# Row maxima rounded by a one-element maximum, GpSimd's norm columns moved, and a feed-forward front taken tile by tile

## What was changed

Four parts. First, the bf16 rounding of the row maxima becomes a `tensor_reduce` with a maximum over one element instead of a `tensor_copy`; the value is the same. Second, GpSimd does its first-norm columns or the bias addition ahead of the second norm's columns in each turn, and VectorE does the first-norm moments of odd turns ahead of the division. Third, the last turn is divided into its two tiles with PSUM banks of their own from the weighing to the residual; ScalarE copies their transposed attention; for the last two turns the largest normalised value comes from each row's highest and lowest residual, mean and deviation, and the normalised values themselves are written after it. Fourth, `UP` takes chunks 2 to 7 in twelve pieces of two chunks instead of four pieces of two and four of four, and GpSimd, not VectorE, rounds chunks 3 and 4.

```diff
@@ -48,10 +48,10 @@
     NT = tokens // P
     NH = 2 * NCH
 
-    UP = [(0, 1, 0), (1, 1, 0)] + [(0, 2, m) for m in range(1, MC)] + [(f, n, m) for f, n in ((2, 2), (4, 4)) for m in range(MC)]
-    BY_DVE = 5
-    UP_BANK = [0, 1, 2, 4, 6, 0, 2, 4, 6, 0, 4, 0, 4]
-    UP_FREE = [0, 0, 0, 0, 0, 2, 3, 4, 5, 7, 9, 10, 11]
+    UP = [(0, 1, 0), (1, 1, 0)] + [(0, 2, m) for m in range(1, MC)] + [(f, 2, m) for f in (2, 4, 6) for m in range(MC)]
+    BY_DVE = 3
+    UP_BANK = [0, 1] + [2 * (k % 4) for k in range(1, len(UP) - 1)]
+    UP_FREE = [0, 0, 0, 0, 0] + [k - 3 for k in range(5, len(UP))]
     UNITS = [(0, 0, 2), (0, 2, 2)] + [(c, 0, TPC) for c in range(1, NCH - 1)] + [(NCH - 1, 0, 2), (NCH - 1, 2, 2)]
 
     with ExitStack() as ctx:
@@ -98,7 +98,8 @@
         stats2, mv2 = sb("stats2", [P, 4, 6]), sb("mv2", [P, NT, 2])
         var2, rstd2 = sb("var2", [P, NT]), sb("rstd2", [P, NT])
         gelu_gap = sb("gelu_gap", [1, 1])
-        amax, amax1, amax_all = sb("amax", [P, NH]), sb("amax1", [P, 1]), sb("amax_all", [P, 1])
+        amax, amax1, amax_all = sb("amax", [P, NH + 2]), sb("amax1", [P, 1]), sb("amax_all", [P, 1])
+        highest, lowest, above, below, farthest = (sb(n, [P, 4]) for n in ("highest", "lowest", "above", "below", "farthest"))
         hmax, hmax1, hmax_all = sb("hmax", [P, len(UP)]), sb("hmax1", [P, 1]), sb("hmax_all", [P, 1])
         sx, inv_x, s1 = sb("sx", [P, 1]), sb("inv_x", [P, 1]), sb("s1", [P, 1])
         sh, inv_h, s2 = sb("sh", [P, 1]), sb("inv_h", [P, 1]), sb("s2", [P, 1])
@@ -165,6 +166,7 @@
             sem("raw_stats2"), sem("stats2_ready"), sem("eps2_added"), sem("rstd2_ready"), sem("xn2_ready"))
         amax_ready, amax_rows, amax_bc, scale_step = sem("amax_ready"), sem("amax_rows"), sem("amax_bc"), sem("scale_step")
         x_scaled = sem("x_scaled")
+        extremes_found = sem("extremes_found")
 
         last_xn2_ready, xnT_psum, xnT_copied, z_dve, z_act, z_pool, q_dve, q_pool = (
             sem("last_xn2_ready"), sem("xnT_psum"), sem("xnT_copied"), sem("z_dve"), sem("z_act"), sem("z_pool"),
@@ -385,17 +387,24 @@
                                           skip_group_check=True)
                 mm.then_inc(wo_done, 1)
 
+            def spread(column, b, rows):
+                nc.tensor.matmul(bank[b][:, 0:P], column[:, 0:1].broadcast_to((P, P)), id_sb, start=True, stop=True,
+                                 skip_group_check=True).then_inc(rows, 1)
+
+            def spread_x():
+                pe.wait_ge(amax_ready, 1)
+                pe.wait_ge(attT_copied, NH)
+                spread(amax1, 5, amax_rows)
+
             def turn_xn2(c):
-                if c == NCH - 1:
-                    pe.wait_ge(last_xn2_ready, 1)
-                else:
-                    pe.wait_ge(xn2_ready, TPC * (c + 1))
+                pe.wait_ge(xn2_ready, min(TPC * (c + 1), NT - 2))
                 if c == 0:
                     pe.wait_ge(v_placed, 2 * NCH)
                 wait(pe, xnT_copied, c)
                 for t in range(TPC):
                     if c * TPC + t == NT - 2:
-                        pe.wait_ge(last_xn2_ready, 2)
+                        spread_x()
+                        pe.wait_ge(last_xn2_ready, 1)
                     mm = nc.tensor.transpose(bank[4][:, t * P:(t + 1) * P], xn2[:, c * TPC + t, :], id_sb)
                 mm.then_inc(xnT_psum, 1)
 
@@ -451,26 +460,46 @@
                         values(c, 4, 1)
                 elif i > NH - 4:
                     turn_xn2(turned_early(i) + 1)
-            weigh(NH - 1)
+            def weigh_last(t, b):
+                if t == 0:
+                    pe.wait_ge(exp_done, 2 * NH)
+                    pe.wait_ge(att_ready, NH - 1)
+                for j in range(PAIRS):
+                    for e in range(2):
+                        mm = nc.tensor.matmul(bank[b][e * SEQ:(e + 1) * SEQ, j * VC:(j + 1) * VC],
+                                              probs[(NH - 1) % 2][:, j // 2, j % 2, t, e, :],
+                                              v_blk[(NCH - 1) % 3][:, HB + 2 * t + e, j, :],
+                                              start=True, stop=True, skip_group_check=True)
+                mm.then_inc(pv_done, 1)
+
+            def turn_att_last(t, b):
+                pe.wait_ge(att_ready, NH + t)
+                nc.tensor.transpose(bank[b][:, 0:P], att[(NH - 1) % 2][:, t, :], id_sb).then_inc(attT_psum, 1)
+
+            def combine_last(t, b):
+                pe.wait_ge(attT_copied, NH + t)
+                if t == 0:
+                    pe.wait_ge(res_ready, NH - 1)
+                nc.tensor.matmul(bank[b][:, P:2 * P], attT[(NH - 1) % 2][:, t, :], w_o, start=True, stop=True,
+                                 skip_group_check=True).then_inc(wo_done, 1)
+
+            weigh_last(0, 6)
+            weigh_last(1, 0)
+            turn_att_last(0, 5)
+            turn_att_last(1, 1)
+            combine_last(0, 7)
+            combine_last(1, 2)
             turn_xn2(NCH - 2)
-            turn_att(NH - 1)
-            combine(NH - 1)
-
-            def spread(column, b, rows):
-                nc.tensor.matmul(bank[b][:, 0:P], column[:, 0:1].broadcast_to((P, P)), id_sb, start=True, stop=True,
-                                 skip_group_check=True).then_inc(rows, 1)
 
             turn_xn2(NCH - 1)
-            pe.wait_ge(amax_ready, 1)
-            pe.wait_ge(attT_copied, NH)
-            spread(amax1, 5, amax_rows)
             pe.wait_ge(weights_quantized, 2)
-            pe.wait_ge(xnT_copied, NCH)
             pe.wait_ge(amax_bc, 1)
-            pe.wait_ge(res_ready, NH)
+            pe.wait_ge(res_ready, NH + 1)
 
             def up(k):
                 first, count, m = UP[k]
+                if UP_BANK[k] == 4:
+                    pe.wait_ge(xnT_copied, NCH)
                 pe.wait_ge(q_dve, min(first + count, BY_DVE))
                 wait(pe, q_pool, first + count - BY_DVE)
                 wait(pe, h_ready, UP_FREE[k])
@@ -564,7 +593,8 @@
 
             def copy_xnT(c):
                 act.wait_ge(xnT_psum, c + 1)
-                act.wait_ge(scale_step, 2 * c + 2)
+                if c < NCH - 1:
+                    act.wait_ge(scale_step, 2 * c + 2)
                 nc.scalar.activation(flat_tiles(xn2, c), bank[4], ACT.Copy).then_inc(xnT_copied, 1)
 
             for i in range(NH):
@@ -594,6 +624,15 @@
                     normalise((i + 4) // 2, (2, 3) if i else range(TPC))
                 if i > 1:
                     normalise2(i - 2)
+            def turn_att_last(t, b):
+                act.wait_ge(attT_psum, NH + t)
+                if t == 0:
+                    act.wait_ge(wo_done, NH - 2)
+                nc.scalar.activation(attT[(NH - 1) % 2][:, t, :], bank[b][:, 0:P], ACT.Copy).then_inc(attT_copied, 1)
+
+            turn_att_last(0, 5)
+            turn_att_last(1, 1)
+            normalise2(NH - 2)
             copy_xnT(NCH - 2)
 
             def gelu(k):
@@ -670,7 +709,7 @@
                 tiles = slice(2 * i, 2 * i + 2)
                 pool.wait_ge(stats2_ready, 2 * i + 2)
                 nc.gpsimd.tensor_scalar(var2[:, tiles], mv2[:, tiles, 1], EPS, None, ALU.add).then_inc(eps2_added, 1)
-                pool.wait_ge(eps2_added, 2 * i + 1 if i < NH - 1 else 2 * NH - 2)
+                pool.wait_ge(eps2_added, 2 * i + 1)
                 nc.gpsimd.tensor_tensor(rstd2[:, tiles], var2[:, tiles], neg_half[:, 0:2], ALU.pow).then_inc(rstd2_ready, 1)
 
             def moments2_of(i):
@@ -692,13 +731,13 @@
                 if c < NCH:
                     rope(n, c)
                 pool.wait_ge(split_done, i + 1)
-                if i > 1:
-                    moments2_of(i - 2)
                 if i % 2 == 1 and (i + 5) // 2 < NCH:
                     moments_of((i + 5) // 2)
                 elif i % 2 == 0:
                     add_bias(i // 2)
-            rstd2_of(NH - 2)
+                if i > 1:
+                    moments2_of(i - 2)
+            moments2_of(NH - 2)
             rstd2_of(NH - 1)
 
             def scale_x(c):
@@ -712,13 +751,14 @@
 
             pool.wait_ge(scale_step, NH + 2)
             pool.wait_ge(q_dve, 1)
-            for c in range(2, BY_DVE + 1):
+            scale_x(2)
+            scale_x(3)
+            round_x(3)
+            for c in (4, 6):
                 scale_x(c)
-            round_x(BY_DVE)
-            scale_x(BY_DVE + 1)
-            scale_x(BY_DVE + 2)
-            round_x(BY_DVE + 1)
-            round_x(BY_DVE + 2)
+                scale_x(c + 1)
+                round_x(c)
+                round_x(c + 1)
 
 
         @block.vector
@@ -758,7 +798,7 @@
                                             X, ALU.max, negate=True).then_inc(max_done, 1)
                 dve.wait_ge(max_done, 2 * i + 2)
                 wait(dve, mT_psum, i - 1)
-                nc.vector.tensor_copy(nmx_parts[i % 2][:, :, 0:8], nmx[i % 2][:, :, :]).then_inc(hi_done, 1)
```

(81 more changed lines are left out.)

## The program it belongs to

```python
def _quant_per_tensor(x):
    scale = jnp.maximum(jnp.max(jnp.abs(x)), MIN_RANGE) / QP      # QP = 127
    return (_ste_round(x / scale), scale)

def _qlinear(x2d, w, b):
    xq, sx = _quant_per_tensor(x2d)
    wq, sw = _quant_per_tensor(w)
    return (jnp.matmul(xq, wq.T) + b[None, :]) * (sw * sx)

x = x + cross_attention(_layernorm(x), ctx, ctx, Wq, bq, Wk, bk, Wv, bv, Wo, bo)   # softmax(q k^T / sqrt(8)) v, with RoPE
h = jax.nn.gelu(_qlinear(_layernorm(x).reshape(-1, 128), w1, b1), approximate=False)
x = x + _qlinear(h, w2, b2)
```

## Where the time went without the edit

| what | value |
|---|---|
| median of 3 runs | 205.54 us (204.82 to 206.09) |
| the profiled execution | 205.01 us, its span 203.2 us |
| busy share of the span: VectorE, TensorE, ScalarE, GpSimd | 83%, 78%, 64%, 48% |
| rounding of the maxima, line 761 | 16 times, mean 531 ns |
| scale for the feed-forward's input known (line 907 ends) | 157.85 us |
| maxima of `hidden` taken from, to (line 924) | 160.47 to 181.09 us |
| end of the last residual (line 963) | 201.02 us |

### One profiled run, no edit

How to read it: one execution, slowest core, us unless ns; L and a number is a source line. 1 busy time by engine, 2 the same in 40 slices (tenths; PEclk the granted TensorE clock), 3 DMA queues, 4 the chain that set the end, 5 groups by cost and what they waited for, 6 DMA issues and landing times. The chain is left out here.

```text
span 203.2 us, 8179 instructions
## 1 busy us (share of the span) xinstructions
PE 158.9 (78%) x3459; PEld 110.2 (54%) x3460; DVE 167.9 (83%) x400; ACT 130.2 (64%) x188; POOL 98.3 (48%) x154
## 2 busy tenths in 40 slices
PE   0686679998899999999989999989853557356953
PEld 0244456776677767767767677667731212024751
DVE  6369657889999999998998899995955797988995
ACT  8529375395577666747757737735732897909990
POOL 8389641684765855857758448304211690000000
PEclk9999999999999999999999999999996586955698
DMA  5994721011011010010110110100000000000255
GB/s 167 288 329 167 212 94 46 16 44 56 3 55 52 6 56 29 29 42 29 42 42 16 56 45 16 60 3 3 3 0 0 2 0 0 0 0 29 78 154 155
DMA packets 13172, 12.32 MB, mean 61 GB/s; under 512 B 1488, under 2 KB 9680, under 8 KB 13136
## 3 DMA queue, kind: packets, MB, share of 16 engines
q1 hardware_dynamic: 13136, 11.81, 18.0%
HBM read 5.51 MB, written 2.10 MB: 37 GB/s over the span
## 5 line engine op out<-in xcount | busy, mean ns | idle before, releaser
L756 DVE TENSOR_REDUCE nmx<-banks 128x16 f32<-128x1024 f32 x32 | 37.7, 1219 | 9.8 <-PE banks L320 9.8
L579 ACT ACTIVATE hidden<-banks 128x1024 f32<-128x1024 f32 x32 | 31.0, 1021 | 11.1 <-PE banks L352 11.1
L366 PEld LDWEIGHTS banks<-v_blk,hidden 128*64 128x64 f32 x1024 | 31.2, 138 | 6.0 <-issue 5.8
L366 PE MATMUL banks<-v_blk,hidden 128*64 128x18 f32 x1024 | 32.7, 212 | 0.0
L333 PE MATMUL banks<-hidden,rows_k 32*64 32x128 f32 x1024 | 22.4, 280 | 4.3 <-DVE nmx L756 3.5
L672 POOL TENSOR_SCALAR var<-mv 128x2 f32<-128x2 f32 x16 | 3.6, 223 | 44.4 <-DVE mv L794 44.4
L320 PE MATMUL banks<-hidden,rows_q 32*64 32x256 f32 x512 | 18.9, 387 | 3.0 <-ACT hidden L579 1.7
L924 DVE TENSOR_REDUCE hmax<-hidden 128x1 f32<-128x1024 f32 (+2 forms) x13 | 18.3, 1453 | 2.5 <-ACT hidden L602 2.5
L333 PEld LDWEIGHTS banks<-hidden,rows_k 32*64 32x64 f32 x1024 | 15.1, 131 | 8.1 <-issue 5.1
L575 ACT ACTIVATE mT<-banks 128x128 bf16<-128x128 f32 x16 | 4.4, 278 | 22.8 <-PE banks L344 22.8
L621 ACT ACTIVATE hidden<-hidden,magic_sb,inv_h 128x2048 f32<-128x2048 f32 (+1 forms) x9 | 15.4, 1796 | 4.8 <-DVE inv_h L942 4.8
(11 more groups left out here) (120 smaller groups left out, 347.4 us busy)
## 6 DMA issues: line engine op xcount, KB each, us to landing
res<-in_x SPq DMA_DIRECT2D x8, 256.0 KB, 5.3
hidden<-in_ctxT SPq DMA_DIRECT2D x8, 256.0 KB, 6.0
hidden<-rows_k SPq DMA_DIRECT2D x32, 64.0 KB, 2.3
hidden<-rows_q SPq DMA_DIRECT2D x32, 64.0 KB, 1.9
out<-res SPq DMA_DIRECT2D x6, 256.0 KB, 2.2
late_sb<-in_late SPq DMA_DIRECT2D x1, 578.0 KB, 5.8
out<-res SPq DMA_DIRECT2D x4, 128.0 KB, 1.8
mid_sb<-in_mid SPq DMA_DIRECT2D x1, 384.5 KB, 6.8
```

Of the source, the lines that this page charges most:

```text
L366: mm = nc.tensor.matmul(bank[6][e * SEQ:(e + 1) * SEQ, (t * PAIRS + j) * VC:(t * PAIRS + j + 1) * VC], probs[i % 2][:, j // 2, j % 2, t, e ...
L579: nc.scalar.activation(probs[i % 2][:, g:g + 2, :, :, :, :].rearrange("p g s t e q -> p (g s t e q)"), scores[:, g:g + 2, :].rearrange("p ...
L756: nc.vector.tensor_reduce(nmx[i % 2][:, g:g + 2, :].rearrange("p g x -> p (g x)"), scores[:, g:g + 2, :].rearrange("p g (x k) -> p (g x) k ...
```

## Expected

Attention was taken as a closed loop through the rounding, VectorE's maxima then set the end, and ScalarE's scaling the last 20 us. Gains of 3.7, 2.8 and 1.9 us sum to 8.4 us, 197.1 us; forecast 197.5 us, range 194.5 to 201.0 us.

## On the chip

Change in run time: -2.8%.

The changed kernel took 200.24 us (median of four runs), the kernel before 205.62 us beside it. One of the four runs took 727.76 us, for a reason that nothing here shows; the ratio of 0.972, with an interval of 0.9654 to 0.9785, leaves it out, and the other three took 198.88 to 200.64 us. The profiled execution took 200.64 us, its span is 198.8 us.

What follows compares the result with a forecast made beforehand.

Steps and rivals of the forecast that it cites:

- The largest term of the sum: Attention loop: roundings no longer held up by GpSimd's work, 0.34 us each, 5.4 us in all, 3.7 us counted.
- a part of the change that the sum counted as nothing: Attention turns: the reordering of GpSimd's work and of VectorE's moments, counted as no gain.
- The front: Feed-forward's front: last residual begins when its product is ready, normalised values leave the path to the scale; 2.8 us.
- The pieces: Maxima of `hidden`: VectorE needn't idle 1.51 us, two roundings leave it (0.8 us), smaller pieces cost 0.3 us; 1.9 us gained.
- The feared way to a slower kernel: Moments delay five odd turns by 0.8 us each, extremes the front by 2 us, loop gains nothing: about 208 us.

## Looking back

### Why the prediction was right and wrong

The forecast was 197.5 us, 194.5 to 201.0 us, with 8.0 us gained. Measured were 200.24 us against 205.62 us: the range held, the gain was 5.4 us, two thirds of the forecast. That the range held was in part luck. The largest term of the sum was credited to the new form of the rounding, and what the loop gained is had whole from a part of the change that the sum counted as nothing.

**Main cause.** The changed kernel is faster chiefly in two places: the attention's loop, where the new order of small work on GpSimd and VectorE makes GpSimd's additions end before VectorE rounds the row maxima, and the front of the feed-forward. The order alone, with the rounding left a copy, gave a ratio of 0.9899 (0.9817 to 0.998) and cut the stretch from the first to the last rounding from 120.49 to 117.81 us. Without the new front the ratio was 0.9823 (0.9759 to 0.9887), with it 0.972 (0.9654 to 0.9785), a difference of about 2.1 us. The two intervals overlap, but the traces agree: from the last rounding to the overall maximum of `hidden` it was 37.29 us without the front and 35.06 us with it. In the traces the order is thus worth 2.7 us, the front 2.2 us and the new list of pieces 0.7 to 1.0 us, 5.6 to 5.9 us together; a ratio of 0.972 is 5.8 us.

**The rounding.** The prediction gave the new form of the rounding 3.7 us and counted the reordering as nothing. That step failed. The form alone gave a ratio of 0.9959 (0.9912 to 1.0006). It was right that the copy waits for GpSimd's addition and a one-element maximum doesn't: before, the eleven copies that took longer than 0.18 us each ended 0.03 to 0.05 us after such an addition, and the maximum took 0.19 us in every turn. But the subtraction right behind it reads two tiles from SBUF, and it then waited in the copy's place, up to 0.78 us instead of 0.19 us. In the profiled executions the four longest turns behind the first came down by 1.6 us with the form alone and by 2.7 us with the order alone. With the new order in place, putting the copy back left the ratio at 0.9743 (0.9672 to 0.9814), no different from the change's 0.972, and those four turns at 31.16 us against 31.24 us.

**Why the order does it.** Before, GpSimd did the second norm's columns, then the first norm's, and only then RoPE's multiplication and addition, so that the addition ran into the rounding: it ended at 87.41 us where the copy was issued at 86.31 us. With both orders it ended at 100.10 us, with the copy begun at 100.06 us. GpSimd's half isn't enough by itself. With its order alone GpSimd idled 3.47 us for VectorE's moments and the copy took 0.80 us; the four turns came down by 1.4 us instead of 2.7 us. The ratio was 0.9939 (0.9903 to 0.9974), an interval that overlaps that of both orders, so that this rests on the traces. VectorE's half alone wasn't measured.

**The size of that term.** 3.7 us were forecast; the stretch from the first to the last rounding came out 2.7 to 3.1 us shorter in the kernels with both orders where no pause and no low clock fell into a late turn. One of these turns lasted 8.70 us before, and the forecast set it against the next one's 7.67 us; freed of the wait the four turns still took 7.76 to 7.95 us.

**The front.** For the last turn taken tile by tile 2.8 us were forecast up to the known scale, and 2.7 us came (15.68 to 12.95 us). What was missed is that 0.5 us went back right behind it: ScalarE still copies the last turned values when the scale comes, so its scaling of the second chunk is later relative to the scale, and VectorE waits 0.61 instead of 0.21 us.

**The pieces.** For the new list of pieces 1.9 us were forecast, most of it the 1.51 us for which VectorE idled ahead of the last four pieces. With the old front the new list was worth 1.0 us (22.60 to 21.61 us from the scale to the overall maximum of `hidden`), inside the changed kernel 0.67 us (22.78 to 22.11 us), where the ratio with the old list was 0.9738 (0.9671 to 0.9806). The forecast took the pieces to wait for GpSimd's rounding of all four of their chunks; it rounded three, VectorE the fourth. And the idle time wasn't all GpSimd's doing. TensorE ran at its half clock there (granted 0.50), and ScalarE's gelu began 2.00 us after GpSimd's last rounding; in a kernel with the same list and front where it began after 1.16 us the idle time was 0.67 us. With the new front it was nil, since VectorE's own work ahead of those pieces ended some 0.8 us later.

**What is left.** In the changed kernel's profile one turn took 9.79 us, against 7.84 us with the same code for the attention and the old list of pieces. TensorE paused in it for 0.51 us and was then granted the half clock (0.64 in the mean). With the rounding a copy again the same pause came without the low clock and cost about 0.4 us. Both kernels with the whole change have this pause, and none of the other six has one in a late turn. What causes the pause, why the clock fell behind it in one of the two, and whether they belong to the change stays open; there is one profiled execution for each kernel. Another 0.8 us of the last stretch (22.74 us against 21.94 us) go with a granted clock of 0.63. The last stretch is of the longer kind in three of the eight profiled kernels, one of them without the front and one with both orders alone, so it isn't a mark of the whole change.

The feared way to a slower kernel, VectorE's moments ahead of the division delaying five odd turns by 0.8 us each, didn't happen: those turns stayed at 7.67 to 7.69 us. That the division's result is awaited only later would explain it, but no run tests this.

### What to carry to other kernels

When a short VectorE instruction takes several times its least duration and ends with a GpSimd instruction, look at what stands behind it too: another form may only hand most of the wait to the next instruction with two SBUF inputs. Moving GpSimd's work out of the way, into the time in which it idles anyway, removed the wait for both; and such a move has to be followed to the engine that feeds GpSimd. An idle time read from one profile beside matmuls is a price only at that clock: see what clock TensorE was granted there, and what else the waiting engine will have to do by then once the rest has changed.

### What the runs showed of the hardware

- A VectorE copy of 32 elements a partition (f32 to bf16) takes 0.18 us, and up to 1.16 us beside a GpSimd `tensor_tensor` of 512; it then ends within 0.05 us of it. A `tensor_reduce` of the same size took 0.19 us in all sixteen turns of the kernel with the new form alone, also beside the same GpSimd work. A `tensor_tensor` with both inputs in SBUF took up to 0.78 us there instead of 0.19 us.
- TensorE's granted clock went to half its value (1.2 GHz) in a turn before which it had been busy 7.00 of 7.10 us and had then paused for 0.51 us. In another kernel the same pause left the clock at 1.00. The turn took 9.79 us in the one and 8.37 us in the other; 7.84 us is what it takes with neither and 7.99 to 8.01 us where the copy is held up.
